# Swapping the operands of an attention value product, so that its output comes out transposed

## The diff under test

The value product takes the values as the stationary operand and moves the transposed weights, so that two heads write the two halves of the output's partitions, already transposed. The row sums' reciprocals are made at full width (512 elements on each of 128 partitions), transposed on the tensor engine (`rT`, ahead of the window's weight transposes), copied from PSUM to `RB`, and multiplied with the output. The transposes of the output go away, `oT` moves to the end of the same step, and its second copy goes away. The scratch space of the dynamic DMA is set smaller.

```diff
     def attention_starts(layer, w):
+        steps.append(("rT", layer, w))
         steps.extend(("pT", layer, w, u) for u in range(3))

     def attention_ends(layer, w, between):
-        steps.extend([("pv", layer, w, 0), ("pT", layer, w, 3), ("pv", layer, w, 1)])
+        steps.extend([("pv", layer, w, 0), ("pT", layer, w, 3)])
         steps.extend(between)
-        steps.extend([("pv", layer, w, 2), ("pv", layer, w, 3), ("norm", layer, w)])
+        steps.extend([("pv", layer, w, 1), ("norm", layer, w)])
...
-            if s > 2:
-                steps.append(("oT", layer, s - 2))
             steps.append(("sim", layer, s, 0))
-            if s == 2:
-                steps.append(("oT", layer, s - 2))
...
             steps.extend([("exp", layer, s, 2), ("exp", layer, s, 3)])
+            if s:
+                steps.append(("oT", layer, s - 1))
...
         steps.append(("zT", layer, FF_GROUPS[0][0]))
         attention_starts(layer, last)
-        steps.extend([("oT", layer, last - 1), ("zT", layer, FF_GROUPS[0][1])])
+        steps.append(("zT", layer, FF_GROUPS[0][1]))
         attention_ends(layer, last, [("wo", layer, last - 1), ("zT", layer, FF_GROUPS[0][2])])
+        steps.append(("oT", layer, last))
         steps.extend(("gate", layer, 0, m) for m in range(2))
-        steps.extend([("oT", layer, last), ("var", layer, last - 1), ("gate", layer, 0, 2), ("gate", layer, 0, 3),
+        steps.extend([("var", layer, last - 1), ("gate", layer, 0, 2), ("gate", layer, 0, 3),
                       ("wo", layer, last)])
...
# TensorE
-                            head = head_of(u, i)
-                            cols = slice(head * DH, (head + 1) * DH)
+                            pair = 2 * a + i
                             for blk in blocks(layer, w):
-                                last = nc.tensor.matmul(o_ps[:, cols], PT[:, u, i, blk, :], V[:, (w - 1 + blk) % 4, cols],
-                                                        start=(blk == blocks(layer, w)[0]), stop=(blk == 1))
+                                for r in range(2):
+                                    head = 2 * pair + r
+                                    last = nc.tensor.matmul(o_ps[r * DH:(r + 1) * DH, pair * P:(pair + 1) * P],
+                                                            V[:, (w - 1 + blk) % 4, head * DH:(head + 1) * DH],
+                                                            PT[:, 2 * a + r, i, blk, :],
+                                                            start=(blk == blocks(layer, w)[0]), stop=(blk == 1),
+                                                            skip_group_check=True)
...
-                    elif kind == "oT":
-                        pe.wait_ge(o_norm, win(layer, w) + 2)
-                        srcs = [On[:, 2 * i:2 * i + 2, :].rearrange("p h d -> p (h d)") for i in range(NHP)]
-                        transposes(a_unit("oT", layer, w), srcs).then_inc(a_ready, 1)
+                    elif kind == "rT":
+                        pe.wait_ge(recip_done, win(layer, w) + 1)
+                        bank = a_unit("rT", layer, w)
+                        for i in range(NHP):
+                            last = nc.tensor.transpose(bank[:, i * P:(i + 1) * P], Ri[:, i * P:(i + 1) * P], Id[:])
+                        last.then_inc(a_ready, 1)
...
# ScalarE
+                    elif kind == "rT":
+                        act.wait_ge(o_norm, win(layer, w) + 1)
+                        evacuate(RB[:], a_full("rT", layer, w).rearrange("p (a t) -> p a t", a=NHP))
                     elif kind == "oT":
-                        bank = a_full("oT", layer, w).rearrange("p (a t) -> p a t", a=NHP)
-                        nc.scalar.activation(OT[0][:], bank, ACT.Copy)
-                        evacuate(OTf, bank)
+                        act.wait_ge(o_norm, win(layer, w) + 2)
...
+                        nc.scalar.activation(OT[0][:], OTf[:], ACT.Copy).then_inc(ot_high, 1)
...
# VectorE
+                    elif kind == "rT":
+                        dve.wait_ge(exp_done, (win(layer, w) + 1) * NHP)
...
+                        nc.vector.reciprocal(Ri[:].rearrange("p (h d) -> p h d", d=DH), bcast(Rs[:, two(w), :], 1, DH)).then_inc(recip_done, 1)
                     elif kind == "norm":
-                        dve.wait_ge(exp_done, (win(layer, w) + 1) * NHP)
-                        nc.vector.reciprocal(Ri[:, two(w), :], Rs[:, two(w), :]).then_inc(recip_done, 1)
-                        dve.wait_ge(recip_done, win(layer, w) + 1)
+                        dve.wait_ge(a_free, A["rT", layer, w] + 1 + RING_A)
                         dve.wait_ge(o_ready, win(layer, w) + 1)
-                        nc.vector.tensor_tensor(On[:], o_ps[:].rearrange("p (h d) -> p h d", d=DH), bcast(Ri[:, two(w), :], 1, DH),
+                        nc.vector.tensor_tensor(OTf[:], o_ps[:].rearrange("p (a t) -> p a t", a=NHP), RB[:],
                                                 ALU.mult).then_inc(o_norm, 1)
...
-    nc = _bacc.Bacc("TRN2", target_bir_lowering=False, num_devices=CORES)
+    nc = _bacc.Bacc("TRN2", target_bir_lowering=False, num_devices=CORES, dynamic_dma_scratch_size=1024)
```

More of the change, by code:

```diff
@@ L1039, in ffn_units @@
     for kind, *key in steps:
-        if kind in ("xT", "v", "pT", "oT", "zT", "gate", "mixUp"):
+        if kind in ("xT", "v", "pT", "rT", "zT", "gate", "mixUp"):
             order.append(("A", kind, *key))
@@ L1102, in build_ffn @@
         Rs = sb("Rs", [P, 2, HEADS])
-        Ri = sb("Ri", [P, 2, HEADS])
-        On = sb("On", [P, HEADS, DH])
-        OTf = On[:].rearrange("p h d -> p (h d)").rearrange("p (a t) -> p a t", a=NHP)
+        Ri = sb("Ri", [P, INNER])
+        OTf = sb("OTf", [P, NHP, P])
+        RB = sb("RB", [P, NHP, P])
         OT = [sb(f"OT{i}", [P, NHP, P], F32R) for i in range(2)]
@@ L1123, in build_ffn @@
         out_staged, out_high, out_split = sem("out_staged"), sem("out_high"), sem("out_split")
-        ot_low = sem("ot_low")
+        ot_high, ot_low = sem("ot_high"), sem("ot_low")
         h_high, h_low = sem("h_high"), sem("h_low")
@@ L1151, in qwin, with window_before @@
             return layer * NW + w + 1
+        def window_before(layer, w):
+            return divmod(win(layer, w) - 1, NW)
         def two(w):
@@ L1323, in _ @@
                     elif kind == "pv":
-                        u = key[1]
-                        if u == 0:
+                        a = key[1]
+                        if a == 0:
                             pe.wait_ge(o_norm, win(layer, w) + 1)
-                        a_emptied("pT", layer, w, u)
+                        a_emptied("pT", layer, w, 2 * a + 1)
                         for i in range(2):
-                            head = head_of(u, i)
-                            cols = slice(head * DH, (head + 1) * DH)
+                            pair = 2 * a + i
                             for blk in blocks(layer, w):
-                                last = nc.tensor.matmul(o_ps[:, cols], PT[:, u, i, blk, :], V[:, (w - 1 + blk) % 4, cols],
-                                                        start=(blk == blocks(layer, w)[0]), stop=(blk == 1))
-                        if u == NHP - 1:
-                            last.then_inc(o_ready, 1)
-                    elif kind == "oT":
-                        pe.wait_ge(o_norm, win(layer, w) + 2)
-                        srcs = [On[:, 2 * i:2 * i + 2, :].rearrange("p h d -> p (h d)") for i in range(NHP)]
-                        transposes(a_unit("oT", layer, w), srcs).then_inc(a_ready, 1)
+                                for r in range(2):
[5 more added lines that the diff above has]
+                                                            skip_group_check=True)
+                        if a == 1:
+                            last.then_inc(o_ready, 1)
+                    elif kind == "rT":
[4 more added lines that the diff above has]
+                        last.then_inc(a_ready, 1)
                     elif kind == "wo":
@@ L1435, in _ @@
                         evacuate(PT[:, u, :, k, :], bank[:, :, k, :])
+                    elif kind == "rT":
+                        act.wait_ge(o_norm, win(layer, w) + 1)
+                        evacuate(RB[:], a_full("rT", layer, w).rearrange("p (a t) -> p a t", a=NHP))
                     elif kind == "oT":
-                        bank = a_full("oT", layer, w).rearrange("p (a t) -> p a t", a=NHP)
-                        nc.scalar.activation(OT[0][:], bank, ACT.Copy)
-                        evacuate(OTf, bank)
+                        act.wait_ge(o_norm, win(layer, w) + 2)
+                        if win(layer, w):
+                            act.wait_ge(d_ready, DU["wo", *window_before(layer, w)] + 1)
+                        nc.scalar.activation(OT[0][:], OTf[:], ACT.Copy).then_inc(ot_high, 1)
                     elif kind == "splitWo":
@@ L1632, in _ @@
                     elif kind == "oT":
```

(15 more changed lines are left out.)

## The program it belongs to

```python
def local_attention(q, k, v):             # 8 heads of 64, windows of 128 tokens
    bq = q.reshape(b, h, w, WINDOW, d) * QK_SCALE
    bk, bv = (look_around(bk), look_around(bv))   # the window before and the own one
    sim = jnp.einsum('bhwid,bhwjd->bhwij', bq, bk)
    sim = jnp.where(mask, -jnp.finfo(sim.dtype).max, sim)
    attn = jax.nn.softmax(sim, axis=-1)
    out = jnp.einsum('bhwij,bhwjd->bhwid', attn, bv)
    return out.reshape(b, h, n, d)

o = o.transpose(0, 2, 1, 3).reshape(b, n, INNER)  # in _layer, DEPTH = 2
x = x + o @ wo
```

## The kernel as it stood

| quantity | before |
|---|---|
| time, median of three runs | 506.46 us (505.45 to 508.78) |
| profiled execution: span on the slowest core (its own time is its span; no other was recorded) | 502.6 us (cores 495.8 to 502.6) |
| TensorE matmul busy (PE) | 394.6 us, 79% |
| TensorE weight load busy (PEld) | 329.1 us, 65% |
| VectorE busy (DVE) | 312.0 us, 62% |
| ScalarE busy (ACT) | 204.2 us, 41% |
| GpSimd busy (POOL) | 188.7 us, 38% |
| granted TensorE clock, mean, slowest core | 0.871 |
| TensorE on the chain that ended last | 42% of the span; the value product's line L1333 6% |

### One profiled run, no edit

The page is one execution under the profiler, slowest core; times in us unless marked ns, Lnnn a source line. Parts: engine busy times, 40 slices in busy tenths (PEclk is TensorE's granted clock), DMA queues, the critical chain, the costliest instruction groups (busy, mean ns, idle before and its releaser), DMA issues.

```text
span 502.6 us, 6328 instructions; the slowest of 8 cores (495.8 to 502.6 us)
## 1 busy us (share of the span) xinstructions
PE 394.6 (79%) x2264; PEld 329.1 (65%) x2264; DVE 312.0 (62%) x619; ACT 204.2 (41%) x492; POOL 188.7 (38%) x124
## 2 busy tenths in 40 slices
PE   0953678786799998897895987398885988689797
PEld 0451457675556586685795986388664878679686
DVE  4999999999721256655737234934858474532634
ACT  1542310012342523572834545144447465345242
POOL 3162449530225047653725002605556092200600
PEclk9977778889589999898957779799999798698899
DMA  7700014000301003000031200300000003000000
GB/s 164 220 1 1 1 43 128 0 0 1 126 0 44 0 1 97 0 3 1 5 115 54 80 7 5 97 2 1 0 2 0 2 11 112 2 5 8 4 33 21
DMA packets 13997, 17.58 MB, mean 35 GB/s; under 512 B 1446, under 2 KB 12432, under 8 KB 13968
## 3 DMA queue, kind: packets, MB, share of 16 engines
q1 hardware_dynamic: 13968, 17.19, 11.6%
HBM read 15.88 MB, written 0.66 MB: 33 GB/s over the span
## 4 chain that ended last, share of the span: by engine, by line
PE 42%; issue 8%; DVE 8%; ACT 6%; DMA 5%; POOL 0%; DVEq 0%
PE qk_ps L1242 7%; PE o_ps L1333 6%; DMA XS<-XM 5%; PE d_ps L1379 4%; PE d_ps L1266 4%; PE d_ps L1350 4%; PE a_ps L1251 4%; PE d_ps L1309 3%; PE a_ps L1273 2%; ACT SM L1428 2%; PE a_ps L1235 2%; PE d_ps L1251 2%; DVE HT L1682 2%; PE a_ps L1242 2%; PE a_ps L1321 2%
## 5 line engine op out<-in xcount | busy, mean ns | idle before, releaser
L1497 POOL TENSOR_TENSOR Rn<-Ssum,Half 128x16 f32<-128x16 f32 (+1 forms) x11 | 30.7, 2795 | 90.9 <-DVE Ssum L1605 90.9
L1333 PE MATMUL o_ps<-V,PT 128*128 128x64 f32 x304 | 49.7, 326 | 1.0 <-ACT PT L1394 1.0
L1333 PEld LDWEIGHTS o_ps<-V,PT 128*128 128x128 f32 x304 | 48.2, 244 | 2.4 <-ACT PT L1394 1.1
L1242 PE MATMUL qk_ps<-Wqkv,XT 128*128 128x512 f32 x126 | 38.1, 459 | 12.9 <-issue 10.6
L1628 DVE CUSTOM_DVE_ANT_0 SM<-d_ps,Mk 128x256 f32<-128x256 f32 (+1 forms) x80 | 28.2, 405 | 31.7 <-PE d_ps L1309 31.5
L1428 ACT ACTIVATE SM<-SM,Nb 128x256 f32<-128x256 f32 (+1 forms) x80 | 38.8, 492 | 13.1 <-DVE Nb L1628 13.1
L1242 PEld LDWEIGHTS qk_ps<-Wqkv,XT 128*128 128x128 f32 x126 | 27.1, 221 | 20.6 <-issue 14.1
L1309 PE MATMUL d_ps<-KT,QT 64*128 64x128 f32 x304 | 24.6, 304 | 19.0 <-DVE Nb L1628 15.4
L1394 ACT ACTIVATE PT<-a_ps 128x512 f32<-128x512 f32 (+1 forms) x40 | 21.1, 584 | 41.4 <-PE a_ps L1321 41.4
L1251 PE MATMUL d_ps<-ZT,W 128*128 128x384 f32 (+3 forms) x144 | 26.1, 335 | 13.5 <-DVEq L1685 13.5
L1309 PEld LDWEIGHTS d_ps<-KT,QT 64*128 64x128 f32 x304 | 20.9, 204 | 23.4 <-DVE Nb L1628 16.2
(11 more groups left out here) (202 smaller groups left out, 959.5 us busy)
## 6 DMA issues: line engine op xcount, KB each, us to landing
Stage<-wqkv SPq DMA_DIRECT2D x2, 1536.0 KB, 8.5
Stage<-w SPq DMA_DIRECT2D x2, 1364.0 KB, 7.4
Stage<-w SPq DMA_DIRECT2D x2, 640.0 KB
m_X<-x SPq DMA_DIRECT2D x8, 128.0 KB, 4.8
MixerMlp<-state_in SPq DMA_DIRECT2D x1, 1024.0 KB, 10.1
MixerMlp<-state_out_t SPq DMA_DIRECT2D x1, 1024.0 KB, 13.0
MixerMlp<-up_wt SPq DMA_DIRECT2D x1, 1024.0 KB, 7.4
MixerMlp<-down_wt SPq DMA_DIRECT2D x1, 1024.0 KB, 9.9
```

The costliest lines, as they stand in the source:

```text
L1242: last = nc.tensor.matmul(bank, lhs[x][c], Wqkv[y][:, c, part * INNER:(part + 1) * INNER], start=(c == 0 and (x, y) == HIGH_LOW[0]), stop= ...
L1333: last = nc.tensor.matmul(o_ps[:, cols], PT[:, u, i, blk, :], V[:, (w - 1 + blk) % 4, cols], start=(blk == blocks(layer, w)[0]), stop=(blk ...
L1497: nc.gpsimd.tensor_tensor(Rn[:, heads(w)], Ssum[:, heads(w)], Half[:, heads(w)], ALU.pow).then_inc(rn_done, 1)
```

## Measured

Change in run time: +5.9%.

The changed kernel took 534.95 us (median; 533.83 to 535.90) beside 507.62 us (505.45 to 509.46) for the kernel before on the same chip. The ratio is 1.0588, with a 95% interval of 1.0539 to 1.0636: slower by about 6%.

The account below looks back on a forecast made before the run. The prediction took the tensor engine's own order to bound the attention steps, its work and new waits both counting. Savings of 15 plus about 7 us against about 12 plus 8 lost gave 2 us gained: 504 us, range 491 to 519.

Parts of the forecast that it names:

- The value product: Attention steps, tensor engine: sixteen records fall from 1.89 to 1.16 us if pairs overlap, saving 15 us in ten windows.
- pairs that do not overlap: Value product's pairs, each record still moving 128 columns: time goes up, kernel ends near 522 us with the reciprocals' waits.
- The reciprocal's length: Vector engine: reciprocal grows from 8 to 512 columns, 5 ns per further column, so about 2.7 us, an estimate.
- about 3 us each, 6 a layer: Two later steps of each layer: reciprocal stands between the first masks and all weight transposes, costing this wait.
- 4 to be lost: End of a layer: transposes wait some 9 us for subtraction and reciprocal; only 4 counted, since later work waited anyway.
- A gain counted that the same move ate: Subtraction ahead of the last masks moves to an earlier step: 2 to 5 us a layer, about 7 for both.

## Review

### Why the prediction was wrong

The prediction was 504 us (491 to 519), about as before; measured were 534.95 against 507.62 us, 5.9% slower. Ratios below are to the kernel before on the same chip. The main cause is that the tensor engine must transpose the reciprocals ahead of all weight transposes of the window, and stands still for them: 43.3 us of waits on core 5 in the changed kernel, none of this kind before. With nothing changed but these transposes and their copy moved behind the output projection, the reciprocal as long as it was, the waits fell to 4.7 us and the kernel to 0.986 of the time before, from 1.059.

- **The value product: right, and too small.** The prediction gave 15 us if the two halves of the array overlap as those of the scores do. They do: sixteen records took 1.09 us, and busy time fell from 46.8 to 22.6 us on core 5, 24 us. The old cost had been priced at 1.89 us for sixteen records, which holds at a granted clock of 1.00; all 304 records would then have taken 36 us, but in the late steps eight records alone took 1.81 us at 0.50. Without any reciprocals the kernel ran at 0.959 of the time before, so gains outweigh the rest of the change there, though that run lacks the output's transposes too and does not price the swap alone. The case that the prediction gave for a slower kernel, pairs that do not overlap, did not happen; the time ended on that side by another way.
- **The reciprocal's length: nearly right.** Estimated at 2.7 us from two narrow reciprocals, measured at 3.35 us. The 0.65 us more, ten times, does not explain 27 us.
- **The step that failed: the wait for the reciprocal, "about 3 us each, 6 a layer" in the two later steps and, of some 9 us at a layer's end, "4 to be lost".** Together they gave 20 us for two layers. The trace of the changed kernel shows 4.9 us in each of the four late steps, 10.0 and 10.5 us at the two layers' ends and 1.6 us in each layer's first window, 43.3 us in all. The prediction charged only the reciprocal's length, but the engine stands from the end of its scores, and four masks come ahead of the reciprocal. At the end it charged less than half of the gap, on the ground that later work had waited anyway; but all of that work stands behind the same instruction, so nothing filled the gap. With the reciprocal cut to 8 columns and a copy, in the same place, 31.7 us of waits were left and the ratio was still 1.031.
- **A gain counted that the same move ate.** The prediction credited 7 us for both layers because the subtraction behind the output's copy, moved to an earlier step, no longer held up the masks. The scores' waits for masks did vanish, from 16.1 us on core 5, and without any reciprocals they stayed away (0.5 us). But the scores' waits for keys rose from 3.8 to 16.3 us through the same move (the last point below), so of 20.0 us idle ahead of the scores 16.3 were left.
- **Missed: the lower clock after a long wait.** Behind the 4.91 us wait, twelve weight transposes took 2.77 us at a granted clock of 0.50, the lower of TensorE's two levels, 1.2 and 2.4 GHz; in the kernel before they took 1.53 us at 1.00 in the late steps. Over the kernel these transposes rose from 22.5 to 29.1 us and the scores from 24.8 to 29.0, and core 5's granted clock from 200 us on fell from 0.88 to 0.84. This cost is not the reciprocal's alone: with no reciprocals, the fourth step's twelve transposes, behind a 5.00 us wait for the keys and the scores, still took 2.82 us at 0.50, and the fifth step's, behind a wait of 1.56 us, took 1.53 us at 1.00.
- **Missed: the output's copy on the scalar engine.** Moved to the end of its own step, it waits there for the scaled output (15.6 us in ten windows) and holds back the copies of values and keys behind it. The tensor engine's waits for keys rose from 3.8 to 16.3 us, for values from 2.5 to 8.0. With only this copy and the subtraction behind it put back to their old place the ratio was 1.032 instead of 1.059.

On core 5 the tensor engine's groups add up, busy and idle together, before against after: value product 47.8 to 24.5, weight transposes 24.1 to 29.5, scores 44.8 to 45.3, the output's transposes against the reciprocals' 6.9 to 52.9, the transposes of the next window's input 7.2 to 12.8. That is 34 us more in these five groups; the projections around them gave some back (output projection 24.9 to 16.5, queries and keys 50.7 to 45.2); the rest lies in smaller groups. The core's span grew by 25.7 us.

On the value product a page bears. The Trainium skill, "TensorE: Matmul & The Clock Gate", section "Measured speedup vs the span model", has matmuls on separate column tiles run at the same time, 2.38 times as fast for three. The trace agrees in kind, for two tiles: sixteen records of the value product took 1.09 us after and 1.89 us before, both at a granted clock of 1.00.

### What to carry to other kernels

Price an instruction that waits by all that its engine has behind it in order, and from the moment the engine arrives there to the moment the last piece of the foreign chain is done, not by the length of the piece that grew. An operand that is needed only at the end of a step, such as a scale, is made early but consumed late: moving four transposes and their copy down the list was worth about 7 points of 100 here, while shortening the operation that they waited for was worth under 3. Moving a copy to an earlier step can cost more than it saves, if it makes its engine wait ahead of copies that others need: putting it back was worth 2.7 points here.

### What the runs showed of the hardware

The vector engine's reciprocal took 3.35 us for 512 columns and 0.20 for 8, 6.2 ns for each further column, while a plain copy of the same width took 0.43 us. The ten long reciprocals of core 5 took 3.344 to 3.349 us, one of them entirely inside GpSimd's 5.94 us subtraction, but the copy beside the same subtraction grew to 4.15 us and ended 0.28 us after it. The Trainium skill, "SBUF — State Buffer", section "SBUF: two separate sides", says that the vector engine and GpSimd share a pair of ports as an exclusive lock, which an operation in a two-port mode or with two SBUF inputs needs. By that rule the copy would have run in such a mode and the reciprocal would not; the durations fit, and no run shows the mode itself.
